# Graph edges in tiles of two 64-slot units: fewer groups, more work in three of the seven passes

**Trace summary.** One profiled execution on the slowest core, in us unless ns is written; L12 is line 12 of the kernel. 1 busy time (PEld: TensorE's weight loads), 2 busy tenths in 40 slices (PEclk: granted clock), 3 DMA queues, 4 the chain that ended last, 5 costly groups with the idle time before them and its releaser, 6 DMA issues. The chain is left out here.

```text
span 8304.2 us, 164353 instructions
## 1 busy us (share of the span) xinstructions
PE 6105.0 (74%) x41195; PEld 4171.2 (50%) x41196; DVE 4942.5 (60%) x13987; ACT 2654.1 (32%) x5743; POOL 1320.4 (16%) x1232
## 2 busy tenths in 40 slices
PE   1454554277767677666997799688888999899996
PEld 1333333144456454422775699466663333377775
DVE  6555555455542666676113344555558999877776
ACT  2100000144450566500774000366660000044443
POOL 0677777200000233300000000000000000000000
PEclk9999999855567899898998899677778999999998
DMA  1000000100020122100334200111110000022221
GB/s 70 2 3 3 3 3 3 40 3 3 3 96 2 52 72 73 61 6 20 94 94 104 45 2 2 58 56 57 57 57 5 2 2 2 14 56 55 55 55 34
DMA packets 258954, 295.47 MB, mean 36 GB/s; under 512 B 53888, under 2 KB 250872, under 8 KB 257073
## 3 DMA queue, kind: packets, MB, share of 16 engines
q1 hardware_dynamic: 231308, 285.63, 11.5%
q0 software_dynamic: 27520, 8.06, 1.5%
HBM read 159.65 MB, written 132.97 MB: 35 GB/s over the span
## 5 line engine op out<-in xcount | busy, mean ns | idle before, releaser
L1365 DVE TENSOR_REDUCE gat_max_group_top<-gat_max_ps_m 125x1 f32<-125x512 f32 x1880 | 1186.8, 803 | 122.5 <-PE gat_max_ps_m L1339 110.3
L501 POOL DMA_INDIRECT slots<-place_stage,place_stage_i x825 | 983.9, 1193 | 360.1 <-issue 357.5
L1337 PE MATMUL gat_max_ps_m<-gat_max_marks,g_axis 128*125 128x512 bf16 x1880 | 818.5, 435 | 126.8 <-DVE gat_max_group_top L1365 84.3
L1095 ACT ACTIVATE gat_score_hot<-gat_score_ps_apart 125x512 bf16<-125x512 f32 x1504 | 815.0, 598 | 275.6 <-PE gat_score_ps_apart L1088 275.4
L1804 PE MATMUL gat_sum_ps_y<-gat_sum_y,gat_sum_oh 128*125 128x260 f32 x3008 | 746.5, 391 | 56.5 <-issue 55.1
L1337 PEld LDWEIGHTS gat_max_ps_m<-gat_max_marks,g_axis 128*125 128x125 bf16 x1880 | 251.0, 133 | 926.3 <-DVE gat_max_group_top L1365 923.9
L1881 DVE TENSOR_TENSOR gat_sum_y<-gat_sum_z,gat_sum_y 128x256 f32<-128x256 f32 x1504 | 569.6, 420 | 230.4 <-ACT gat_sum_y L1847 230.4
L764 DVE TENSOR_TENSOR first_counts<-first_counts,build_blk 125x125 f32 x1504 | 430.8, 286 | 340.5 <-PE build_blk L732 136.7
L1088 PE MATMUL gat_score_ps_apart<-gat_score_marks,g_axis 128*125 128x512 bf16 x1504 | 582.6, 463 | 43.8 <-DMA gat_score_marks<-marks 38.3
L1804 PEld LDWEIGHTS gat_sum_ps_y<-gat_sum_y,gat_sum_oh 128*125 128x125 f32 x3008 | 535.2, 188 | 156.3 <-issue 83.1
L1023 PE MATMUL prop_acc<-prop_parts,second_counts 125*125 125x192 bf16 x6250 | 532.1, 249 | 87.8 <-DMA second_counts<-countsd 65.4
(11 more groups left out here) (400 smaller groups left out, 10709.6 us busy)
## 6 DMA issues: line engine op xcount, KB each, us to landing
stash_h<-gat_score_z SPq DMA_DIRECT2D x376, 136.0 KB, 1.7
gat_sum_z<-stash_h SPq DMA_DIRECT2D x376, 136.0 KB, 2.1
stash<-gat_score_z SPq DMA_DIRECT2D x376, 132.0 KB, 1.7
gat_sum_z<-stash SPq DMA_DIRECT2D x376, 132.0 KB, 2.1
countsd<-first_counts SPq DMA_DIRECT2D x1, 17089.8 KB
second_counts<-countsd SPq DMA_DIRECT2D x1, 17089.8 KB
slots<-place_stage,place_stage_i POOLq DMA_INDIRECT x825, 2.6
sort_attrs<-in_edge_attr_dram SPq DMA_DIRECT2D x1, 6445.3 KB
```

What stands on the lines that cost most here:

```text
L501: pool.indirect_dma_start(out=rows, out_offset=bass.IndirectOffsetOnAxis(stage_i[:, half, t:t + 1], 0), in_=stage[:, half, t, :], in_offse ...
L1095: act.activation(self.hot[s][k % HOT][:, :], self.ps[s][:, :], ACT.Relu).then_inc(self.ready, 1)
L1337: pe.matmul(bank[:, :], g.axis[:, 1, 1, :], marks.group(k // GH, k % GH), start=True, stop=False)
L1365: v.tensor_reduce(group_top[b][:, h:h + 1], ps_m[(k * H + h) % 8][:, :], AX_X, ALU.max).then_inc(reduced, 1)
```

**Timings so far.**

| | us | period of a group |
|---|---|---|
| time, median of 3 | 8,311.95 | |
| profiled execution: time, span | 8,305.96, 8,304.2 | |
| TensorE busy, VectorE busy, ScalarE busy in the span | 6,105.0, 4,942.5, 2,654.1 | |
| `build`: first to last add | 1,636.0 to 2,405.1 | 2.05 |
| `gat2_score`: first to last collecting sum | 2,759.7 to 3,489.2 | 1.94 |
| maxima of layer 2: window 3,600 to 3,700, 197 instructions of VectorE, 2 a group | 100 | 1.02 |
| sums of layer 2: first to last add | 3,923.5 to 4,487.8 | 1.50 |
| `gat_score`: first to last collecting sum | 5,277.9 to 6,232.8 | 2.55 |
| maxima of layer 4: window 6,600 to 6,800, 407 instructions of VectorE, 5 a group | 200 | 2.46 |
| sums of layer 4: first to last add | 7,242.8 to 8,225.4 | 2.62 |

**Computes.**

```python
edge_index = jnp.stack([src, dst])
h = jnp.maximum(_layernorm(x), 0.0)
x = x + sage(h, edge_index)        # three layers: mean of x[src] over the edges into dst, two products
h = jnp.maximum(_layernorm(x), 0.0)
x = x + gatv2(h, edge_index)       # leaky(xl[src] + xr[dst]) @ att, softmax per dst, weighted sum of xl[src]
h = jnp.maximum(_layernorm(x), 0.0)
x = x + appnp(h, src, dst)         # ten steps of a normed sum of h[src] over dst
h = jnp.maximum(_layernorm(x), 0.0)
x = x + gat(h, edge_index, edge_attr_16)   # four heads, softmax per dst, edge attributes in the scores
```

**Patch.** A cell now fills units of 64 slots, and a tile of 128 holds two units, each with a source chunk of its own (the target chunk is still that of the group). The map has 1,216 tiles, so 304 groups. Where the source chunk matters, there is an instruction per unit: two count matmuls and two adds a tile in `build`, two source gathers a tile in the score passes, whose one-hots lie in a buffer with blank columns so that each unit's has zeros in the other unit's slots. The register loads are made by group; in the score passes they stand behind the gather of the group before. `gat2_score` has two buffers for each spread. In `build` and in the column matmuls of `gat_score` the axis rows past the eighth, zero before, are +1 and -1 in equal numbers.

```diff
-NI = 94
+NI = 76
 NT = U * NI
+UNIT = P // 2
+UT = P // UNIT
+SPREAD = P + UNIT
...
-            tile_no = s2.sb("tile_no", [NI, U], F32)
+            unit_no = s2.sb("unit_no", [NI, U * UT], F32)
...
-                    for u in range(U):
-                        done(v.tensor_scalar(hits[:, :], ends[:, :], tile_no[:, u:u + 1], None,
+                    for u in range(U * UT):
+                        done(v.tensor_scalar(hits[:, :], ends[:, :], unit_no[:, u:u + 1], None,
                                              ALU.is_le, ALU.add, accum_out=tb[:, u:u + 1]))
...
+                middle = KM + (P - KM) // 2 - 0.5
+                v.tensor_scalar(sides[:, :], g.iota_part[:, :], middle, 2.0, ALU.is_lt, ALU.mult).then_inc(sides_set, 1)
+                v.wait_ge(sides_set, 1)
+                v.tensor_scalar(sides[:, :], sides[:, :], -1.0, None, ALU.add).then_inc(sides_set, 1)
...
+                pool.memset(g.axis_full[:, :, :], 1.0).then_inc(axis_clear, 1)
+                pool.wait_ge(sides_set, 2)
+                pool.wait_ge(axis_clear, 2)
+                pool.tensor_scalar(g.axis_full[:, :, :], g.axis_full[:, :, :], sides[:, 0:1], None, ALU.mult
+                                   ).then_inc(axis_clear, 1)
...
 # build_counts
-        blk = [st.ps(f"blk{k}", [LO, 512], F32) for k in range(4)]
+        blk = [[st.ps(f"blk{k}_{u}", [LO, 512], F32) for u in range(UT)] for k in range(2)]
...
-                                       g.axis[:, 0, :, :].rearrange("k s l -> k (s l)"), start=True, stop=True)
+                                       g.axis_full[:, :, :].rearrange("k s l -> k (s l)"), start=True, stop=True)
...
-                    pe.wait_ge(added, (n + 1) * GRP)
+                    pe.wait_ge(added, (n + 1) * GRP * UT)
                     for t in range(GRP):
-                        mm = pe.matmul(blk[k % 4][:, t * LO:(t + 1) * LO], oh[k % 4][:, t, 0:LO],
-                                       oh[k % 4][:, t, LO:2 * LO], start=True, stop=True)
+                        for u in range(UT):
+                            e = slice(u * UNIT, (u + 1) * UNIT)
+                            mm = pe.matmul(blk[k % 2][u][:, t * LO:(t + 1) * LO], oh[k % 4][e, t, 0:LO],
+                                           oh[k % 4][e, t, LO:2 * LO], start=True, stop=True)
...
-                        if k % GH == 0:
-                            cell = chunks_of(nc, v, where, i * 2 + k // GH, HALF, most=CH * CH - 1)
+                        cell = chunks_of(nc, v, where, n, GRP * UT, most=CH * CH - 1)
                         v.wait_ge(multiplied, n + 5)
-                        for t in range(GRP):
-                            cells = counts[:, bass.ds(cell[(k % GH) * GRP + t] * LO, LO)]
-                            v.wait_ge(added, (n + 4) * GRP + t)
-                            v.tensor_tensor(cells, cells, blk[k % 4][:, t * LO:(t + 1) * LO], ALU.add
+                        for t in range(GRP * UT):
+                            cells = counts[:, bass.ds(cell[t] * LO, LO)]
+                            v.wait_ge(added, (n + 2) * GRP * UT + t)
+                            v.tensor_tensor(cells, cells, blk[k % 2][t % UT][:, t // UT * LO:(t // UT + 1) * LO], ALU.add
                                             ).then_inc(added, 1)
...
 # Hots
+    def unit(self, k, t, u):
+        at = (t * UT + u) * SPREAD - u * UNIT
+        return self.hot[0][k % HOT][:, at:at + P]
...
 # gat2_score (gat_score alike)
-                        if k % GH == 0:
-                            chunk = chunks_of(nc, pe, where, i * 2 + k // GH, HALF)
-                            to = chunks_of(nc, pe, dsts, i * 2 + k // GH, GH)
+                        if k == 0:
+                            chunk, to = chunks_of(nc, pe, where, n, GRP * UT), chunks_of(nc, pe, dsts, n, 1)
...
                         for t in range(GRP):
-                            cs = chunk[(k % GH) * GRP + t]
                             out = ps_x[b][:, t * ROOM:t * ROOM + W]
-                            e = slice(t * P, (t + 1) * P)
-                            pe.matmul(out, hots.hot[0][k % HOT][:, e],
-                                      l_parts[:, bass.ds(cs, 1), :].rearrange("p a f -> p (a f)"),
-                                      start=True, stop=False)
-                            mm = pe.matmul(out, hots.hot[1][k % HOT][:, e],
+                            for u in range(UT):
+                                pe.matmul(out, hots.unit(k, t, u),
+                                          l_parts[:, bass.ds(chunk[t * UT + u], 1), :].rearrange("p a f -> p (a f)"),
+                                          start=(u == 0), stop=False)
+                            mm = pe.matmul(out, hots.hot[1][k % HOT][:, t * P:(t + 1) * P],
                                            r_parts[:, bass.ds(cd, 1), :].rearrange("p a f -> p (a f)"),
                                            start=False, stop=True)
                         mm.then_inc(gathered, 1)
+                        if k + 1 < KT:
+                            chunk, to = chunks_of(nc, pe, where, n + 1, GRP * UT), chunks_of(nc, pe, dsts, n + 1, 1)
...
 # gat_score, columns
-                        mm = pe.matmul(ps_o[k % 2][:, t * LO:(t + 1) * LO], marks.tile(h, q, t), g.axis[:, 0, 1, :],
+                        mm = pe.matmul(ps_o[k % 2][:, t * LO:(t + 1) * LO], marks.tile(h, q, t), g.axis_full[:, 1, :],
```

More of the change, by code:

```diff
@@ L49 @@
 DX = D + 2
-assert NT >= (EDGES + CH * CH * (P - 1)) // P + CH * (GRP - 1) and LO * CH == NODES and EP * ET == EDGES
+assert NT * UT >= (EDGES + CH * CH * (UNIT - 1)) // UNIT + CH * (GRP * UT - 1) and LO * CH == NODES and EP * ET == EDGES
 REC = 6
@@ L248, in sort_edges @@
         with Stage(nc, "prefix") as s2:
-            tiles = s2.sb("tiles", [CH, CH], F32)
+            units = s2.sb("units", [CH, CH], F32)
             upto = s2.sb("upto", [CH, CH], F32)
@@ L254, in sort_edges @@
             ends = s2.sb("ends", [NI, CH * CH], F32)
-            tile_no = s2.sb("tile_no", [NI, U], F32)
+            unit_no = s2.sb("unit_no", [NI, U * UT], F32)
             hits = s2.sb("hits", [NI, CH * CH], F32)
[L257 to L260, removed]
+            tb = s2.sb("tb", [NI, U * UT], F32)
+            td = s2.sb("td", [NI, U * UT], F32)
+            ts = s2.sb("ts", [NI, U * UT], F32)
+            srcs = s2.sb("srcs", [NI, U * UT], I32)
             dsts = s2.sb("dsts", [NI, KG], I32)
-            cells = s2.sb("cells", [NI, U], I32)
+            cells = s2.sb("cells", [NI, U * UT], I32)
             chain_sem = s2.sem("chain")
@@ L269, in _ @@
                 def _(pool):
-                    pool.iota(tile_no[:, :], [[1, U]], base=0, channel_multiplier=U,
+                    pool.iota(unit_no[:, :], [[1, U * UT]], base=0, channel_multiplier=U * UT,
                               allow_small_or_imprecise_dtypes=True).then_inc(numbered, 1)
@@ L286, in _ @@
                     sp.wait_ge(found, 1)
-                    sp.dma_start(g.src_dram.rearrange("a (i u) -> (a i) u", u=U), srcs[:, :]).then_inc(map_out, 16)
+                    sp.dma_start(g.src_dram.rearrange("a (i u) -> (a i) u", u=U * UT), srcs[:, :]).then_inc(map_out, 16)
                     sp.dma_start(g.dst_dram.rearrange("a (i u) -> (a i) u", u=KG), dsts[:, :]).then_inc(map_out, 16)
-                    sp.dma_start(g.cell_dram.rearrange("a (i u) -> (a i) u", u=U), cells[:, :]).then_inc(map_out, 16)
+                    sp.dma_start(g.cell_dram.rearrange("a (i u) -> (a i) u", u=U * UT), cells[:, :]).then_inc(map_out, 16)
                     sp.wait_ge(map_out, 48)
@@ L300, in _ @@
                     v.wait_ge(chain_sem, done.n)
[L301 to L304, removed]
+                    done(v.tensor_scalar(units[:, :], pre[:, :, EPAD], UNIT / 2 - 0.5, 1.0 / UNIT, ALU.add, ALU.mult))
+                    done(v.tensor_scalar(units[:, :], units[:, :], MAGIC, MAGIC, ALU.add, ALU.subtract))
+                    done(v.tensor_tensor_scan(upto[:, :], units[:, :], units[:, :], 0.0, ALU.add, ALU.bypass))
+                    done(v.tensor_tensor(base[:, :], upto[:, :], units[:, :], ALU.subtract))
                     row_end = upto[:, CH - 1:CH]
-                    done(v.tensor_scalar(row_end, row_end, 1.0 / GRP, (GRP - 1) / (2.0 * GRP), ALU.mult, ALU.add))
+                    done(v.tensor_scalar(row_end, row_end, 1.0 / (GRP * UT), (GRP * UT - 1) / (2.0 * GRP * UT),
+                                         ALU.mult, ALU.add))
                     done(v.tensor_scalar(row_end, row_end, MAGIC, MAGIC, ALU.add, ALU.subtract))
-                    done(v.tensor_scalar(row_end, row_end, float(GRP), None, ALU.mult))
+                    done(v.tensor_scalar(row_end, row_end, float(GRP * UT), None, ALU.mult))
                     v.sem_inc(summed, 1)
@@ L315, in _ @@
                         out=pre[:, :, :], in0=base[:, :].rearrange("p (c a) -> p c a", a=1)
-                        .to_broadcast([CH, CH, EPAD + 1]), scalar=float(P), in1=pre[:, :, :],
```

(66 more changed lines are left out.)

2 lines of the change are left out of this document (1 added, 1 removed).

**Estimate beforehand.** The prediction took the count stage as bound by VectorE's adds, each waiting for another, with TensorE waiting for them. Its sum was 8,312 - 547 + 541 + 60 + 5 = 8,371; it predicted 8,370 us, range 8,110 to 8,620.

**Effect.** New time over old: 1.0170, so slower.

The kernel after the change takes 8,449.7 us (8,447.6 to 8,453.8) against 8,309.8 before: a ratio of 1.0170, 95% interval 1.0158 to 1.0183. The profiled execution has a span of 8,445.8 us.

What follows compares the result with a forecast made beforehand.

Steps and rivals of the forecast that it cites:

- four stages with unchanged work: Both maxima and both sums: the same work per group as before, so 72 groups fewer save 547 us.
- the adds: Count stage on VectorE: 8 adds a group, not 4, at 0.42 us each, plus the load: 1,310 us against 769, 541 lost.
- the pause for the load of 8 numbers: Count stage: each group's own load of 8 numbers costs the adds a gap put at 0.95 us (estimate).
- The first score stage: `gat2_score`: from 1.94 to 2.6 us a group, 790 us over 304 groups, 60 us lost.
- The two added terms: First score stage, per group: four more matmuls add about 0.35 us; loads of 9 numbers about 1.1 in place of 0.58.
- The 0.2: First score stage: deeper buffering gives back 0.2 us a group.
- The second score stage: `gat_score`: 2.55 us a group becomes 3.45 by the same additions, then 3.15 by a better clock; 957 us, no change.
- the filled axis rows: Second score stage: they should raise the granted clock, only 0.75 there, taking the period from 3.45 to 3.15 us.
- The way to the other side: Score stages: loads behind the gather run under queued matmuls, saving about 100 and 150 us; time 8,060; faster given 0.35.
- +5: Sixteen more counting passes of 0.86 us, less smaller reads, cost 5 us.

**Why the prediction had the side right and the size wrong.**

The forecast was 8,370 us, 58 us slower than the 8,312 it started from; the kernel took 8,449.7, 140 us slower.

**The main cause.** A tile of two 64-slot units needs two adds in the count stage (the pass that builds the count matrices), and that stage is VectorE's row of adds, each waiting for the one before. It grew from 769 to 1,249 us, 480 more, while the four stages with unchanged work gave back 545 together; the two score stages, at +144 and +91, then turned the gain into a loss. With the second unit's adds left out the count stage took 728 us and the whole kernel 7,926 us, 381 under the kernel before, which ran beside it in 8,307. So these adds are the largest part and enough to decide the sign, but not alone in that: with the loads made for four groups at once as before, or with the second source gathers left out, the kernel also came out faster than before (8,224 and 8,204 us). The forecast named the adds and wrote 541 for 480. Its pitch of 0.42 us an add held (8 adds in 3.29 us); the pause for the load of 8 numbers came out at 4.11 - 8 x 0.42 = 0.75 us a group, not 0.95.

**Four stages with unchanged work.** 547 us were forecast; the two sums gave 298 and the two maxima 247. Right.

**The first score stage: the step that failed.** The forecast went from 1.94 us a group, added 0.35 for the extra gathers (the matmuls that fetch rows of the source chunk) and 0.52 for the loads, and took 0.2 off, because the spreads (the matmuls before the one-hots) now have two buffers: 2.6. The period was 2.87. The two added terms were nearly right: TensorE's idle time rose from 0.52 to 1.02 us a group and the rest of its period from 1.42 to 1.86, and with the second gathers left out the stage took 133 us less, 0.44 a group. The 0.2 is what did not come. The spread's weight loads waited 53 us for ScalarE in the stage before and 3 after, so the wait that the buffer removes is gone; but before the spread's matmuls TensorE had been idle 4.9 us in all, so there was next to nothing to give back, and after the change it was ScalarE that sat idle, 1.44 us a group. No run takes the second buffer away alone. Of the 144 us the stage lost, the forecast had 60.

**The second score stage: the other step that failed.** Here 3.45 us a group (2.55 and the same two terms make 3.42) was cut to 3.15 because the filled axis rows should raise the granted clock. The period was 3.45 and the stage lost 91 us where no change was forecast. The clock did rise, from 0.75 to 0.87, but it stood at 0.87 with the rows zero again as well, and the kernel took 8,447 us so. The filled rows did nothing measurable, and what raised the clock stays open. The Trainium skill (TensorE: Matmul & The Clock Gate, section "What's actually happening") says that the clock is set by how busy the engine has been recently; the trace agrees as far as this pair goes, with TensorE busy 769 and 771 us of 1,040 and the clock the same. That the sum before the cut met the period exactly is luck in part: it was made from a stage at 0.75 and met one at 0.87.

**What the loads were worth.** The way to the other side was that loads placed behind the gather run under matmuls still queued while the clock goes to full, and give 250 us. They did not: TensorE stood idle about 1 us behind most gathers, 255 us in the first score stage and 242 in the second. With the same numbers kept through the loops the kernel took 7,129 us, 1,320 less; the same edit took 647 off the kernel before. So the change, which doubles the numbers of a tile and loads them four times as often, made loads and what hangs on them about 670 us dearer, and without them it would have gained 531. Of this, 225 is loading by group and not for four groups at once: with that undone the changed kernel took 8,224 us, 1% faster than the kernel before. The rest is shared by the longer loads, the address instructions that go with each number, and the granted clock, which rose with the loads gone (0.87 to 1.00 in the second score stage, 0.75 to 0.99 there in the kernel before); the runs do not part them. This overlaps with the costs by stage above and is not to be added to them.

**In one sum.** Fewer groups took 545 us from four stages. The count stage added 480, the score stages 144 and 91; 30 came off elsewhere, 28 of them a wait at the start of the kernel: +140. The forecast had -547, +541, +60, 0 and +5. The two score stages were 175 us too cheap in it, the count stage 61 too dear and the rest 33 too dear. So misses of opposite sign hid a part of each other, and that the forecast came as near as 80 us is luck in part.

**What to carry to other kernels.**

When tiles are packed more densely by splitting them, count what each piece costs on the engine that is serial in that stage: a fifth fewer groups here could not pay for 1.6 times the adds (2,432 for 1,504) in a row that was already the bound. Look whether a register load in a loop is time in the open: here TensorE idled about 1 us at most of them, though they stood behind matmuls just issued, and loading for four groups at once took 225 us off. And do not book a gain from a second buffer or a higher clock before the trace shows that the engine stands idle for the wait it removes (here 4.9 us in a whole stage), or that the clock answers to what is changed.

**What the runs showed of the hardware that was not expected.**

A register load cost much the same on TensorE's and VectorE's queues: 0.30 us for one number (TensorE's queue alone), 0.59 for 8 on both, 1.29 and 1.10 for 16, 2.35 and 2.10 for 32; so between 8 and 32 numbers each cost 0.06 to 0.07 us.

An address formed from a register costs on VectorE's queue as well: with one such 57 ns instruction before each add the adds followed at 0.42 us; with one before every eighth, and no loads, at 0.32, though an add is busy 0.286 either way. No run took the address instructions away without the loads.

Leaving out four matmuls a group in the second score stage took its granted clock from 0.87 to 0.53, and TensorE, with less to do, was busy more of the time (83 us in 100 against 74). So its busy share was no sign of how much work it had, nor of its clock.
